# Masks ahead of the stage work in every slot on VectorE, in a fused attention and tree feed-forward kernel

### Which function is being tuned?

```python
# 16 sequences of 128 tokens, width 128
x = x + xattn(layernorm(x), ctx, ctx)      # autocorrelation attention: FFT products, top 9 lags, softmax
x = x + ffn(layernorm(x))

def fff(x, node_w, node_b, w1, b1, w2, b2):           # once each for q, k and v
    cur = 0
    for _ in range(4):                                # route a token down a tree of 16 leaves
        cur = 2 * cur + 1 + (x @ node_w[cur] + node_b[cur] >= 0)
    sel = one_hot(cur - 15, 16)
    hidden = relu(x @ w1[leaf] + b1[leaf]) * sel      # all 16 leaves of 64 units, then masked
    return sum_over_leaves(hidden @ w2[leaf]) + sel @ b2
ffn = softmax(q @ k.T / sqrt(128)) @ v
```

### What does the change do?

In each of the 24 slots of a group, the call that masks step s + 4 (or makes its low part) stands before the slot's stage work on VectorE and no longer behind it. No instruction is added or taken away, and no other engine's order changes. The calls for the next group's first four steps, and those of slots 20 to 23, stay where they were.

```diff
                 at = FIRST if g == 0 else LATER
                 for s in range(STEPS):
+                    if s + AHEAD < STEPS:
+                        split_masked(g, s + AHEAD)
                     if g == 0:
                         if s == at["ninth"]:
                             found = ninth_lag(1)
...
                         if s == at["weigh2"]:
                             lag_weights(i, dropped)
-                    if s + AHEAD < STEPS:
-                        split_masked(g, s + AHEAD)
                     if j is not None and s in (STEPS - AHEAD, STEPS - AHEAD + 1):
                         split_masked(j, s + AHEAD - STEPS)
```

### Where does the old version spend its time?

The page is one execution under the profiler, slowest core; times in us unless marked ns, Lnnn a source line. Parts: engine busy times, 40 slices in busy tenths (PEclk is TensorE's granted clock), DMA queues, the critical chain, the costliest instruction groups (busy, mean ns, idle before and its releaser), DMA issues.

```text
span 229.6 us, 3542 instructions
## 1 busy us (share of the span) xinstructions
PE 214.6 (93%) x1113; PEld 174.3 (76%) x1113; DVE 152.7 (66%) x377; ACT 143.2 (62%) x294; POOL 138.0 (60%) x131
## 2 busy tenths in 40 slices
PE   7888888999999899999999989999989999999983
PEld 6876776887888567778888667878867878888862
DVE  2558876796667894776679777685686537555522
ACT  3436663664834777586456697575568675888861
POOL 4391808588654757965546575178466812989850
PEclk9999999999999999999999999999999999999999
DMA  6999000039200000774300001962100039540001
GB/s 190 341 292 328 4 0 3 17 79 196 83 12 1 0 0 20 168 152 91 96 0 0 0 4 41 227 158 64 34 0 0 0 90 201 143 91 0 4 0 46
DMA packets 19171, 18.24 MB, mean 79 GB/s; under 512 B 1360, under 2 KB 18032, under 8 KB 19152
## 3 DMA queue, kind: packets, MB, share of 16 engines
q1 hardware_dynamic: 18960, 17.83, 31.4%
q10 hardware_dynamic: 192, 0.18, 0.3%
HBM read 16.56 MB, written 1.44 MB: 78 GB/s over the span
## 4 chain that ended last, share of the span: by engine, by line
PE 66%; DVE 17%; ACT 9%; issue 5%; DVEq 1%; POOL 0%; POOLq 0%
PE hid_ps L630 7%; PE hid_ps L628 7%; PE hid_ps L629 7%; PE mlp_ps L658 6%; PE mlp_ps L659 6%; PE mlp_ps L664 6%; DVE gated L1149 4%; ACT masked_hi L850 3%; ACT w_raw L872 2%; DVE x_norm L1006 2%; PE mlp_ps L484 2%; PE turn_ps L542 2%; PE hid_ps L637 2%; PE turn_ps L694 2%; PE turn_ps L543 2%
## 5 line engine op out<-in xcount | busy, mean ns | idle before, releaser
L461 POOL TENSOR_TENSOR masked_lo<-gated,masked_hi 128x512 fp32r<-128x512 f32 x76 | 97.3, 1292 | 60.2 <-ACT gated L856 59.2
L850 ACT ACTIVATE masked_hi<-gated 128x512 fp32r<-128x512 f32 x76 | 47.8, 630 | 50.6 <-DVE gated L1149 50.6
L1149 DVE SCALAR_TENSOR_TENSOR gated<-hid_ps,b_col,w_raw 128x512 f32<-128x512 f32 x76 | 55.9, 747 | 29.3 <-PE hid_ps L630 25.6
L856 ACT ACTIVATE gated<-gated 128x512 f32<-128x512 f32 x76 | 47.0, 618 | 0.0
L658 PE MATMUL mlp_ps<-masked_hi,w_hi 128*128 128x512 f32 x96 | 41.0, 427 | 0.0
L628 PE MATMUL hid_ps<-x_hi,w_hi 128*128 128x512 f32 x96 | 38.9, 405 | 0.0
L629 PE MATMUL hid_ps<-x_lo,w_hi 128*128 128x512 f32 x96 | 37.9, 395 | 0.0
L664 PE MATMUL mlp_ps<-masked_lo,w_hi 128*128 128x512 f32 x96 | 37.9, 395 | 0.0
L630 PE MATMUL hid_ps<-x_hi,w_lo 128*128 128x512 f32 x96 | 37.9, 395 | 0.0
L659 PE MATMUL mlp_ps<-masked_hi,w_lo 128*128 128x512 f32 x96 | 37.9, 394 | 0.0
L436 POOL TENSOR_TENSOR w_lo<-w_raw,w_hi 128x1024 fp32r<-128x1024 f32 x6 | 14.2, 2382 | 14.6 <-DVE sel_both L1276 6.1
(11 more groups left out here) (145 smaller groups left out, 321.1 us busy)
## 6 DMA issues: line engine op xcount, KB each, us to landing
w_raw<-leaf_rows_dram SPq DMA_DIRECT2D x38, 256.0 KB, 4.5
w_raw<-w_dram SPq DMA_DIRECT2D x6, 512.0 KB, 7.9
ctx_sb<-ctx_dram SPq DMA_DIRECT2D x4, 256.0 KB, 5.9
out_dram<-x_all SPq DMA_DIRECT2D x3, 256.0 KB, 2.3
x_all<-x_dram SPq DMA_DIRECT2D x2, 256.0 KB, 4.4
x_all<-x_dram SPq DMA_DIRECT2D x1, 512.0 KB, 9.9
sel_raw<-sel_rows_dram SPq DMA_DIRECT2D x1, 432.0 KB, 9.1
leaf_rows_dram<-sel_raw SPq DMA_DIRECT2D x4, 96.0 KB, 1.7
```

The source lines that it names most:

```text
L461: nc.gpsimd.tensor_tensor(masked_lo[:, s % BUFFERS], gated[n % GATED_BUFFERS][:], masked_hi[:, s % BUFFERS].bitcast(F32), ALU.subtract).th ...
L850: nc.scalar.activation(masked_hi[:, s % BUFFERS], source, ACT.Relu).then_inc(masked_hi_done, 1)
L856: nc.scalar.activation(buf, buf, ACT.Relu).then_inc(gated_relu_done, 1)
L1149: nc.vector.scalar_tensor_tensor(gated[n % GATED_BUFFERS][:], hid_ps[s % HID_BANKS][:], b1_col[:, s:s + 1], masks[load % MASK_BUFFERS][:, ...
```

### How fast was the old version?

| | before |
|---|---|
| time, median of 3 | 231.95 us |
| profiled execution, its own time | 231.35 us |
| its span in the profile | 229.6 us |
| TensorE busy | 214.6 us (93%) |
| VectorE busy | 152.7 us (66%) |
| ScalarE busy | 143.2 us (62%) |
| GpSimd busy | 138.0 us (60%) |
| VectorE's masks (L1149) | 76, 747 ns each |
| VectorE's low parts (L1160) | 20, 687 ns each |
| granted TensorE clock | full throughout |

### What did the forecast say?

TensorE was taken to set the pace between about 40 and 220 us. Norm waits 3.3, less 1.1 for x_hi, plus 0.9 for the scaling gave 3.1 us more, 235.0 us; 8 times in 10 between 232.4 and 238.0.

### Did it help?

The edit cost 4.0% of the run time.

The kernel became slower: 241.46 us (median of 6 runs, 239.62 to 241.80) against 231.99 us for the kernel before in the same runs. That is 9.5 us between the medians; the ratio over all the runs is 1.0396 (95% interval 1.0359 to 1.0432). The forecast was 235.0 us.

A forecast was written before the change was run, and what follows sets the result against it.

The forecast's parts named there:

- the forecast's cause: VectorE's residual starts behind a mask of 0.74 us, 2.1 us later in group 2, and so delays the second norm.
- A mask at the head of a slot holds the stage while it waits for its hidden product: VectorE's stage work, today ahead of the masks' waits (25.6 us in all over 36 times), afterwards stands behind them.
- The residual starts 2.1 us late, 1.03 us come back, so the norm ends 1.1 us late: VectorE, group 2: residual near 164.75 instead of 162.63; the 1.03 us wait for ScalarE's root guess goes; norm about 1.1 late.
- TensorE waits 3.3 us more for the norm, in three groups: TensorE, already waiting 0.92 us for the second norm in group 2, waits 1.1 us more in each of three groups.
- Of the x_hi wait 1.1 us come back: TensorE, arriving later, waits less for x_hi, 2.4 us today; only 1.1 given back, as the turn feeding it is late.
- The scaling ahead of the output projection costs 0.9 us: VectorE's scaling falls behind a 0.74 us mask with about a slot of slack: some 0.3 us three times.
- The strongest way to the other side: VectorE's masks find products ready, 1.03 us come back three times unpaid: about 228.9 us; chance of over 0.3% faster 0.08.

### Why was the prediction wrong in size and in its cause?

The forecast was 235.0 us, slower by 3 us; the kernel took 241.46 us against 231.99. The direction held, but by another path than the forecast's, so it was right in part by luck: with the mask put back in the slot of the late residual, the forecast's cause, the kernel still took 241.0 us.

**The main cause.** The mask ahead of the second norm (the one behind the attention's residual, whose four batches TensorE transposes next) delays the norm just enough that it runs wholly beside a row of GpSimd subtractions, which stretches it from 2.1 to over 3 us; TensorE starves for it and then works at half clock. With the mask moved ahead in the norm's slot alone, in three groups, the kernel took 241.3 us, all of the loss. With GpSimd's subtractions cut to 8 of 512 columns there, in the kernel with the change and in the one without, the change cost 2.4 us instead of 9.5.

**A mask at the head of a slot holds the stage while it waits for its hidden product.** Right: these waits went from 25.6 to 45.6 us.

**The residual starts 2.1 us late, 1.03 us come back, so the norm ends 1.1 us late.** This is the step that failed. Its first half held: in group 2 TensorE's output projection had shifted by 6.46 us and the residual by 8.62 (162.63 to 171.25), so it came 2.16 us late, and the wait of 1.03 us for the root vanished. But the end of the norm doesn't hang on the residual. With the mask put back in the residual's slot alone the residual came 1.05 us earlier, the norm at the same time, and the kernel took 241.0 us. The sum left out that the mask just ahead of the norm is now the one of its own slot, which waited 0.65 us for a product of the slot just begun; so the norm started 2.1 us behind the root instead of 1.35. By the shifts of the trace the norm of group 2 started 8.07 - 6.46 = 1.6 us late and ended 2.65 us late, not 1.1.

**The norm keeps its length.** Assumed without a word, and wrong: its four instructions took 3.0 to 3.3 us instead of 2.1. Single ones of 0.34 us took up to 1.47 beside GpSimd. The trace of before held the warning: there too the four took 0.34 us in the median and 1.37 us at most, and in each group the long one ended within 0.1 us of a GpSimd subtraction (in group 0 at 77.48, the subtraction at 77.39). The Trainium skill, on its page SBUF — State Buffer, section Who interferes with whom, says that VectorE's two-port modes, which tensor_scalar can enter, and GpSimd's instructions lock a shared pair of ports, so that the later one blocks until the first is done. The trace agrees: in group 0 the norm's second instruction started at 77.63 and took 1.30 us, to 78.93, while a subtraction ran from 77.49 to 78.85. That the norm's instructions were in such a mode no run here shows.

**TensorE waits 3.3 us more for the norm, in three groups.** It waited 5.6 us more (0.9 to 6.5), by the two omissions above: the wait of the mask ahead of the norm and the norm's length.

**The clock.** Not in the forecast at all. After each stretch in which TensorE did little but turn single batches, it worked at half clock for some 3 us; the mean granted clock was 0.979. With products of no use in the wait the clock stayed at 0.997 to 1.0 and the time fell by 3.0 us, to 238.4 us. The Trainium skill, on its page TensorE: Matmul & The Clock Gate, section What's actually happening, says that the clock gate follows how busy the array has lately been; the trace agrees, busy 0.51 of 2.00 us and then half clock.

**Of the x_hi wait 1.1 us come back.** Too little: 1.6 us did, as it fell from 2.4 to 0.8 us. Against it 0.9 us of waiting for x_lo appeared in group 0, where the split now stands behind a mask too.

**The scaling ahead of the output projection costs 0.9 us.** Mis-sized: in groups 1 and 2 TensorE is as late at the projection as it was ahead of it, and in group 0 it fell back by 0.2 us. Another 0.5 us arose in group 0 at the lag weights, an earlier piece of the attention, which the forecast hadn't looked at.

**The strongest way to the other side**, that VectorE lags so far that its masks find their products ready, was not met: in the slot of the norm the mask waited 0.65 us in every group.

**What stays open.** With the mask put back in the norm's slot alone and all other slots changed, the kernel still took 235.6 us, 3.8 more than before. There the norm took 3.1 to 3.3 us inside a row of three subtractions. In the profile that cost 3.0 us in group 2, where TensorE waited 1.8 us for it and half clock followed, and at most 0.4 in each of the others, where the norm started 2 us ahead of TensorE. That the overlap is the cause in group 2 was not tried on that kernel, and neither was where the 2.4 us come from that the change cost with the subtractions cut. How the loss divides among wait, overlap and clock is known by single removals only; they overlap, so 7.0 and 3.0 us are not to be added.

### What carries over to other kernels?

On an engine that works in written order, an instruction that waits for the current slot belongs behind work whose inputs are already there, above all where another engine wants that work one slot later. Before a short step on VectorE is moved, look at what GpSimd does in the window it moves to, and compare the least and the longest duration of that step in the trace before: here 0.34 and 1.37 us, with the long one ending just behind a subtraction, showed the collision already. A late step can cost more than its lateness when TensorE idles for it, since the clock may fall behind it; here that was about 3 of the 9.5 us.

### What did the runs show of the hardware that was not expected?

Four VectorE instructions in a row of three or four GpSimd subtractions of 1.3 us each took 3.0 to 3.3 us with the change, up to 3.9 in group 2 with the norm's slot alone changed, and 1.11 us with GpSimd nearly idle. The four did not wait once only: two of them (three with the norm's slot alone changed) took 0.8 to 1.5 us each instead of 0.34, and each of these ended within 0.1 us of the end of a subtraction. In the kernel before this collision already had its price: with the subtractions cut there it took 228.37 instead of 231.79 us, though its list of waits shows only 0.9 us of TensorE waiting for the norm. How much of these 3.4 us is the collision, and how much GpSimd being free for later steps, was not separated.

With the change, half clock followed three stretches in which no single wait of TensorE was longer than 1.25 us; turns of one batch each, 0.33 us long, stood between the waits and did not keep the clock up. Not every such stretch brought it: with the mask put back in the residual's slot alone, TensorE waited 2.0 us in three waits in group 0, and the clock stayed full there.
